# Seven routing groups of 4, 4, 4, 4, 6, 6, 3 tiles, with the stores of five of them paced one per tile step

## The edit

The boundaries of the groups and the step tables move; there are five paced groups with one pace of 8 (10 for the fifth), where there were three with 10, 9 and 8. The last group behind the loop keeps 3 tiles and the one before it has 6, not 4. Two small tiles, `trash` and `posf`, now lie in parts of `wT`.

```diff
--- before.py
+++ after.py
@@ -36,22 +36,22 @@
     YW = D + E
     NF = FC * YW
     TR = NS * P
-    GROUPS = ((0, 8), (8, 16), (16, 20), (20, 24), (24, 28), (28, NS))
+    GROUPS = ((0, 4), (4, 8), (8, 12), (12, 16), (16, 22), (22, 28), (28, NS))
     NGR = len(GROUPS)
     FIRST = ((0, 4), (4, 8), (8, NT))
     NFG = len(FIRST)
     RANK0, COUNT0 = 256, 448
     W2_PARTS = ((0, 2), (2, 6), (6, 11), (11, E))
     RC = 6 * E
-    PACE = (10, 9, 8)
-
-
-    CHOOSE_AT = {12: 0, 20: 1, 24: 2, 27: 3}
-    WEIGH_AT = {13: 0, 21: 1, 25: 2, 28: 3}
-    ROOMS_AT = {14: 0, 22: 1, 26: 2, 28: 3}
-    PLACE_AT = {15: 0, 23: 1, 26: 2, 28: 3}
-    TANH_AT = {11: 0, 19: 1, 23: 2, 27: 3, 30: 4}
-    RANKS_AT = {12: 0, 20: 1, 25: 2, 28: 3, 31: 4}
+    PACE, PACED = 8, 5
+
+
+    CHOOSE_AT = {8: 0, 12: 1, 16: 2, 20: 3, 26: 4}
+    WEIGH_AT = {9: 0, 13: 1, 17: 2, 21: 3, 27: 4}
+    ROOMS_AT = {10: 0, 14: 1, 18: 2, 22: 3, 28: 4}
+    PLACE_AT = {10: 0, 14: 1, 18: 2, 22: 3, 28: 4}
+    TANH_AT = {7: 0, 11: 1, 15: 2, 19: 3, 25: 4, 30: 5}
+    RANKS_AT = {8: 0, 12: 1, 16: 2, 20: 3, 26: 4, 31: 5}
     LAG = 3
     H_BANKS = (2, 3, 0)
     TAGS_AT = (2, 9)
@@ -204,8 +204,6 @@
         added = sb("added", [P, E])
         shift = sb("shift", [P, 2, E])
         hot_sum = sb("hot_sum", [P, NGR, E], BF16)
-        trash = sb("trash", [P, NS])
-        posf = sb("posf", [P, NR])
         dist = sb("dist", [P, S])
         after = sb("after", [P, P])
         rev = sb("rev", [P, E])
@@ -217,6 +215,8 @@
         rw0 = sb("rw0", [P, E + 1])
         wraw = sb("wraw", [P, 4, D])
         wT = sb("wT", [P, 4, D])
+        trash = wT[:, 0, 0:NS]
+        posf = wT[:, 1, 0:NR]
         bd = sb("bd", [P, 1])
         oscale = sb("oscale", [P, 1])
         stat = sb("stat", [P, 3, NT])
@@ -768,8 +768,8 @@
                 for g in range(NGR):
                     pool.wait_ge(pos_ready, NFG + l * NGR + g + 1)
                     for t in range(*GROUPS[g]):
-                        if g < len(PACE):
-                            pool.wait_ge(y_ev, l * NS + min(NS, t + PACE[g]))
+                        if g < PACED:
+                            pool.wait_ge(y_ev, l * NS + min(NS, t + PACE + 2 * (g == 4)))
                         pool.indirect_dma_start(xs_dram[l + 1][:, :], bass.IndirectOffsetOnAxis(ap=pos[:, t:t + 1], axis=0),
                                                 xrow[:, t, 0:XW], None).then_inc(y_put, 16)
             for t in range(NS):
```

## The computation

```python
def _unipool_layer(xt, router, W1, W2):
    logits = xt @ router
    probs = jax.nn.softmax(logits, axis=-1)
    w = jnp.max(probs, axis=-1)
    idx = jnp.argmax(probs, axis=-1)
    def body(acc, params):
        w1, w2, i = params
        h = jax.nn.silu(xt @ w1) @ w2
        sel = jnp.where(idx == i, w, 0.0)
        return (acc + sel[:, None] * h, None)
    out, _ = jax.lax.scan(body, jnp.zeros_like(xt), (W1, W2, jnp.arange(W1.shape[0])))
    return out
...
x = L0_attn_x
xn = _layernorm(x, axis=-1)
x = x + _L0_attn_ref(xn, ...) + _L0_ffn_ref(xn, ...)     # four layers of the above
xn = _layernorm(x, axis=-1)
x = x + _L1_attn_ref(xn, ...) + _L1_ffn_ref(xn, ...)
```

## Where the time went without the edit

| | |
|---|---|
| median of 3 runs | 625.03 us (624.73 to 627.01) |
| the profiled execution | 628.43 us, span 626.7 us |
| mean granted TensorE clock | 0.951 |
| TensorE busy (matmul) | 574.3 us, 92% |
| VectorE busy | 457.9 us, 73% |
| ScalarE busy | 426.8 us, 68% |
| GpSimd busy | 369.6 us, 59% |
| routing stores (L773) | 93, 90.4 us busy |

### Its profile

The page is one execution under the profiler, slowest core; times in us unless marked ns, Lnnn a source line. Parts: engine busy times, 40 slices in busy tenths (PEclk is TensorE's granted clock), DMA queues, the critical chain, the costliest instruction groups (busy, mean ns, idle before and its releaser), DMA issues.

```text
span 626.7 us, 14509 instructions
## 1 busy us (share of the span) xinstructions
PE 574.3 (92%) x4722; PEld 492.5 (79%) x4722; DVE 457.9 (73%) x1367; ACT 426.8 (68%) x1033; POOL 369.6 (59%) x395
## 2 busy tenths in 40 slices
PE   6999999899999999989999799989966888799996
PEld 6889999579994999949999458967645655677896
DVE  8644558855678556876311889899999999998936
ACT  3375667546675467645677379899988898986532
POOL 5553046700476015743547413686999999998964
PEclk8799999999999999979999989988979988999978
DMA  8955742146421663125321200000000000000002
GB/s 287 336 206 86 202 70 62 52 54 173 79 59 48 93 153 65 53 53 76 71 59 43 75 0 2 1 2 2 0 1 2 0 2 1 2 2 2 2 3 67
DMA packets 104123, 39.86 MB, mean 64 GB/s; under 512 B 85906, under 2 KB 96178, under 8 KB 103922
## 3 DMA queue, kind: packets, MB, share of 16 engines
q1 hardware_dynamic: 98018, 29.34, 20.8%
q0 software_dynamic: 4480, 9.30, 4.4%
q10 hardware_dynamic: 1552, 0.30, 0.2%
HBM read 20.32 MB, written 18.59 MB: 62 GB/s over the span
## 4 chain that ended last, share of the span: by engine, by line
PE 55%; DVE 15%; ACT 13%; POOL 7%; issue 5%; DMA 2%; SPq 1%; DVEq 0%; POOLq 0%; ACTq 0%
PE PS L2394 18%; PE PS L2379 17%; ACT W1s L1992 5%; POOL W1s L891 3%; PE PS L2294 2%; DVE W2s L1433 2%; POOL two_planes L809 2%; PE PS L2591 1%; PE PS L2761 1%; PE PS L2607 1%; PE PS L2525 1%; PE PS L2646 1%; POOL wide L813 1%; ACT W2s L2051 1%; PE PS L2510 1%
## 5 line engine op out<-in xcount | busy, mean ns | idle before, releaser
L773 POOL DMA_INDIRECT sorted_x<-xrow,pos x93 | 90.4, 972 | 130.4 <-DVE pos L1248 102.4
L2379 PE MATMUL PS<-wide,swt 128*128 128x128 f32 x992 | 131.8, 277 | 2.4 <-DVE wide L1316 1.1
L2379 PEld LDWEIGHTS PS<-wide,swt 128*128 128x128 f32 x992 | 120.8, 192 | 4.1 <-issue 2.6
L2394 PE MATMUL PS<-W2s,wide 128*128 x672 | 94.7, 284 | 0.0
L2394 PEld LDWEIGHTS PS<-W2s,wide 128*128 128x128 f32 x672 | 85.8, 191 | 0.1
L1780 ACT ACTIVATE xrow<-PS,tags 128x144 f32<-128x144 f32 (+1 forms) x124 | 46.7, 377 | 44.1 <-PE PS L2394 42.7
L1774 ACT ACTIVATE wide<-PS 128x512 f32<-128x512 f32 x84 | 49.5, 590 | 24.4 <-PE PS L2379 23.0
L891 POOL TENSOR_TENSOR W1s<-W1s,xrow 128x1024 f32<-128x1024 f32 x21 | 49.8, 2377 | 8.2 <-DVE W1s L1580 7.0
L1316 DVE STREAM_TRANSPOSE wide<-wide 128x128 f32<-128x128 f32 x116 | 33.5, 301 | 28.7 <-DMA wide<-sorted_x 28.0
L1992 ACT ACTIVATE W1s<-W1s,ab 128x128 f32<-128x128 f32 x168 | 51.4, 403 | 4.4 <-DVE W1s L1580 4.3
L778 POOL DMA_INDIRECT results<-xrow,pos x31 | 31.1, 1004 | 36.1 <-ACT xrow L1780 23.7
(11 more groups left out here) (437 smaller groups left out, 1381.2 us busy)
## 6 DMA issues: line engine op xcount, KB each, us to landing
wide<-sorted_x SPq DMA_DIRECT2D x224, 32.0 KB
sorted_x<-wide SPq DMA_DIRECT2D x9, 520.0 KB, 3.1
W1s<-in_L_ffn_W_dram SPq DMA_DIRECT2D x1, 4096.0 KB, 20.3
sorted_x<-wide SPq DMA_DIRECT2D x1, 2015.0 KB, 11.6
sorted_x<-xrow,pos POOLq DMA_INDIRECT x109
sorted_x<-wide SPq DMA_DIRECT2D x3, 455.0 KB, 3.6
xres<-in_L_attn_x_dram SPq DMA_DIRECT2D x4, 256.0 KB, 4.7
xrow<-results SPq DMA_DIRECT2D x4, 256.0 KB, 3.9
```

The costliest lines, as they stand in the source:

```text
L773: pool.indirect_dma_start(xs_dram[l + 1][:, :], bass.IndirectOffsetOnAxis(ap=pos[:, t:t + 1], axis=0), xrow[:, t, 0:XW], None).then_inc(y_ ...
L2379: m = pe.matmul(PS[:, bank, f * P:(f + 1) * P], w1st[:, (c - 1) % WB, f * P:(f + 1) * P], xring[:, (c - 1) % R, :], start=True, stop=True)
L2394: m = pe.matmul(PS[:, 4 + t % 2, 0:w], hTs[t % LAG][:, f * P:(f + 1) * P], W2s[:, f * YW:f * YW + (E - 1) * NF + w][:, bass.ds(w2, w)], st ...
```

## Expected

TensorE was taken to bound the loops and GpSimd's stores the changes of layers; 3.7 + 3.5 + 1.8 = 9.0 us on 625.0 gave 634.0 us, range 629.0 to 637.5.

## On the chip

Run time went up by 2.1%.

| | before | after |
|---|---|---|
| median of 10 runs | 627.47 us (624.73 to 629.68) | 639.52 us (636.42 to 644.76) |
| the profiled execution | 628.43 us, span 626.7 | 636.16 us, span 634.3 |

The change makes the kernel slower: the ratio is 1.021, with a 95% interval of 1.0171 to 1.0248, so 12.1 us on these medians. Over ten runs, which take in the three shown ahead of the prediction, the kernel before has a median of 627.47 us, 2.4 us above the median of those three.

What follows compares the result with a forecast made beforehand.

Steps and rivals of the forecast that it cites:

- Ten stores instead of seven behind the last tile: At each change of layers, GpSimd binds throughout and the last store starts at 203.5 against 199.84: 3.7 us more.
- No slack at the first two changes, a part hidden at the third: Changes of layers: 3.7 and 3.5 us paid at the first two; at the third 2.4 us hidden, 1.8 put in.
- The loads follow the last store as before: At the change of layers, the next layer's first loads wait until every store has landed; no time added for this.
- the strongest way to "not slower": At layer changes, evenly paced stores land the last one a microsecond or two sooner; ends near 625; within 0.5% chance 0.09.
- The ranks and placing of one more group, paid by smaller groups: Inside a layer's loop, smaller groups offset the added group's work; no time was put in the sum.
- The base: Whole kernel before the change: 625.0 us, the starting time to which the predicted 9.0 us was added.

## Afterwards

### Why the prediction was right in kind and too small

The main cause of the 12.1 us is the ending of the groups: with 6 and 3 tiles last, more stores stand behind a layer's last tile, and the next layer's loads wait for all of them. With the ending put back to 4 and 3 tiles and all the rest of the change kept, the kernel took 630.9 us against 639.8; with the ending alone put into the kernel before it took 633.7 us against 627.8. The prediction had this cause and its size; it fell short because it put nothing for the loops and stood on a base that was too low.

- **Ten stores instead of seven behind the last tile, with GpSimd as the limit, 3.7 us per change of layers: right, and 0.3 us short.** The last store starts 12.0 us after the last scaling has ended, where it was 8.0. The prediction let the first of the ten start 0.2 us after that end; it started 0.57 us after it, as the store ahead of it had started only at 194.13. Of these 4.0 us, 0.75 go to the pace of the fifth group (11.3 us with that pace taken off). The rest, 3.2, is the group of six: two more stores of 1.27 us each, and positions that come 0.77 us after the last scaling's end (195.60 against 194.83) where those of the group of four came 0.11 us after it (191.93 against 191.82). VectorE starts on them no later, but works 5.71 us on six tiles and 4.96 us on four.
- **No slack at the first two changes, a part hidden at the third, 9.0 us for the three: right.** They grew by 3.39, 3.58 and 1.96 us, 8.9 in all. The loads went 3.78, 3.57 and 3.93 us later after the last scaling's end than before, so 0.4 us was hidden at the first change, nothing at the second and 2.0 us at the third. There TensorE's attention work had ended last; now it waits 0.40 us for the load. That the sum comes within 0.1 us is partly luck: with the changed kernel run again the three grew by 10.2 us.
- **The loads follow the last store as before, which the sum took for granted: right within half a microsecond.** The loads were issued 2.58, 3.10 and 2.31 us after the last store's start before, and 2.37, 2.65 and 2.32 us after it now: at most 0.45 us came back, where the strongest way to "not slower" had hoped for one or two from evenly paced stores. Nor is it the pace that gave it, as with the new ending alone, and no pace there, it was 2.40, 2.49 and 2.34 us. The Trainium skill ("DMA: Bandwidth & Descriptors", section "Anatomy of one DMA — SWDGE (gpsimd) path") puts a fixed cost of about 2.0 us on such a DMA, mostly the receipt of the write. The traces before and after lie around it: the loads follow the last store's start by 2.3 to 3.1 us and the end of its profiled interval by 1.3 to 2.1 us.
- **The ranks and placing of one more group, paid by smaller groups: wrong.** This is the step that failed: the prediction put nothing for the loops, and they grew by 0.68, 0.86 and 0.65 us, 2.2 in all (2.75 with the changed kernel run again). With the small groups kept and the old ending they grew by 2.7 us in all; with the new ending alone by nothing. Smaller groups do not pay for more of them. VectorE's busy time over the span was 447.1 us with five groups (the new ending alone), 457.9 with six (before), 470.4 with seven (after) and 482.4 with eight (the small groups with the old ending), always for the same 31 tiles: each group more takes some 11 to 12.5 us of VectorE, about 4 us in each of the three loops. TensorE, the limit there, feels only what makes it wait. The largest piece comes in step 20: the scalings of tiles 16 and 17 (counted from 0) start 0.31, 0.50 and 0.30 us further apart than before, and in the run again 0.31, 0.87 and 0.31 us. There VectorE chooses the fourth group and TensorE does its ranks, soon after VectorE has placed the third. In the changed kernel run again TensorE stood still there for 0.60 us in the second layer, waiting for VectorE's copy of a tile's weights (L1307), which started only 0.48 us after the last instruction of that placing had ended (168.08). In the first profile it stood still at the same place for 0.23 us.

```profile
168.56 0.60 DVE L1307 COPY swt<-W1s 128x512 f32 x1 [0.48 <-issue]
...
169.21 1.16 PE L2379 MATMUL PS<-wide,swt 128*128 128x128 f32 x8 [0.60 <-DVE swt L1307]
...
170.67 0.22 DVE L1169 TENSOR_TENSOR hot<-rt,first 128x64 bf16<-128x64 f32 x1
...
171.50 0.19 PE L2233 MATMUL PS<-hot,ltri 128*128 128x64 bf16 x1
```

- **The base, too low.** The sum stood on 625.0 us, the median of three runs; over ten runs the kernel before has a median of 627.5, and the profiled execution from which the rows were read had taken 628.4. With this base the same sum gives 636.5 us, with the loops 638.7, of 639.5 measured. The range ended at 637.5 us. Corrected for the base alone or for the loops alone (636.2), the sum stays inside it; corrected for both, it lies 1.2 us past the end.

What stays open: the loops' 2.2 us were placed (more groups cost them, and waits were seen) but not split between ranks, waits and pace by a run of their own, as every run with the small groups also had their pace and the two tiles moved into `wT`. The medians' 12.1 us lie between the 11.1 and the 12.9 us by which the loops and changes of layers grew in the two profiles of the changed kernel, so no further term is called for.

### What to carry to other kernels

Where a phase can start only when everything of the phase before has landed, count the work that cannot start before the last piece is there, and keep that group small: two more tiles in it let the last store start 3.2 us later at each change (two stores of 1.27 us, and 0.7 us more for their positions). Earlier in the loop such stores are hidden: before, GpSimd issued 14 of them in 17 us while TensorE was busy for 16.88 us. A pace on stores does harm where its last wait is for the last tile: here that delayed the end by some 0.8 us per change. Splitting the same tiles into more groups does not leave the work as it was: each group more took some 4 us of VectorE per loop here. What it costs depends on what the limiting engine is waiting for at that point: look at the step in which two groups' chores meet.

### What the runs showed of the hardware

TensorE's granted clock fell during the changes of layers, in some runs and not in others. The busy time by window, of the changed kernel, for its three changes (the clock is the share behind the busy times, ahead of the DMA's):

```profile
114.00:130.00 16.00, 14.26 (x42) 6.24 (x42) 11.17 (x46) 7.93 (x12) 10.57 (x11) 0.79 0.14 46
194.00:209.00 15.00, 13.24 (x47) 5.85 (x46) 11.39 (x47) 7.91 (x13) 10.67 (x11) 0.89 0.16 51
274.00:290.00 16.00, 12.76 (x50) 7.08 (x49) 11.92 (x54) 5.97 (x12) 10.77 (x11) 0.79 0.14 46
```

In the kernel before it was 1.00 from 113 to 126 us and from 191 to 203 us, and 0.76 from 267 to 281 us. Within the second change after it was 1.00 from 197 to 200 us and 0.52 from 200 to 203 us, so close to 1.2 GHz where it is otherwise 2.4; a pair of attention products on L2323 took 1.79 us there, and 1.02 us at full clock. Before the fall TensorE had been idle for 1.76 us, waiting for VectorE's choice; in the kernel before it had been idle at the same point for 1.05 us without a fall. In this execution of the changed kernel the fall cost nothing, as the loads ended last at each change. It is not always so. With the changed kernel run again the clock was below full speed behind the second change's loads:

```profile
212.00:220.00 8.00, 7.18 (x46) 6.92 (x47) 3.24 (x13) 2.17 (x4) 0.00 (x0) 0.79 0.53 66
```

The first scaling then came 6.79 us after TensorE's first use of the loads, against 5.59 us in the first profile, where the clock was 1.00. With the small groups kept and the old ending put back, a fall came in the first change itself:

```profile
117.00:130.00 13.00, 11.81 (x38) 4.90 (x37) 9.89 (x41) 7.39 (x11) 6.77 (x7) 0.87 0.18 52
```

TensorE's attention with its warm-up ended 13.9 us after the last scaling's end there, and 12.7 us after it in the kernel before, and the first tile, whose load had been issued at 127.71 us, was first used only at 130.59. The clock is not the only thing that varies: with the new ending alone the clock was 1.00 behind the second change's loads, and the first scaling came 6.91 us after the first use, as VectorE waited 1.76 us for a later load.
